# A gated cross-attention block with routed experts: five exponentials ahead of the choice of path, and half of the first stacks' loads behind the last row store

**Trace summary.** The page is one execution under the profiler, slowest core; times in us unless marked ns, Lnnn a source line. Parts: engine busy times, 40 slices in busy tenths (PEclk is TensorE's granted clock), DMA queues, the critical chain, the costliest instruction groups (busy, mean ns, idle before and its releaser), DMA issues.

```text
span 648.8 us, 13079 instructions
## 1 busy us (share of the span) xinstructions
PE 625.3 (96%) x4709; PEld 447.0 (69%) x4709; DVE 411.3 (63%) x760; ACT 525.9 (81%) x866; POOL 154.6 (24%) x183
## 2 busy tenths in 40 slices
PE   5999899999999999999999999999999999999995
PEld 4888522233333333333699999999999999999995
DVE  5998502032433334245788679878788888888785
ACT  4777599999999999999655667897989979797850
POOL 4674410001200330051431300412223121414100
PEclk9999999999999999999999999999999999999998
DMA  7999907593989395741101997759777787885084
GB/s 238 282 365 331 355 11 89 59 113 35 199 225 121 45 142 89 92 136 61 54 22 43 229 307 237 261 198 294 248 247 257 246 257 240 286 273 167 24 276 134
DMA packets 75203, 118.24 MB, mean 182 GB/s; under 512 B 11172, under 2 KB 55928, under 8 KB 73976
## 3 DMA queue, kind: packets, MB, share of 16 engines
q1 hardware_dynamic: 66912, 102.38, 58.2%
q0 software_dynamic: 4416, 13.13, 6.9%
q10 hardware_dynamic: 3800, 1.79, 1.2%
HBM read 85.75 MB, written 31.52 MB: 181 GB/s over the span
## 4 chain that ended last, share of the span: by engine, by line
PE 63%; ACT 12%; DVE 12%; issue 7%; DMA 3%; SPq 1%; POOL 1%; ACTq 0%; DVEq 0%
PE pv L1912 20%; PE sc L1877 14%; PE sc L1783 12%; PE sc L2041 6%; PE pv L2041 4%; ACT h_p L1088 3%; ACT h_f L1085 3%; DVE w_p L1496 3%; ACT w_p L1039 3%; DVE h_p L1627 2%; PE mb L1783 1%; PE sc L1841 1%; ACT w_p L1045 1%; DMA w_raw<-in_L_xattn_Wv 1%; DMA w_raw<-in_L_ffn_ew 1%
## 5 line engine op out<-in xcount | busy, mean ns | idle before, releaser
L1055 ACT ACTIVATE prob<-sc 128x1024 f32<-128x1024 f32 x172 | 169.5, 1189 | 6.0 <-PE sc L1877 6.0
L1085 ACT ACTIVATE h_f<-sc,b_sb 128x256 f32<-128x256 f32 (+1 forms) x232 | 94.6, 485 | 62.4 <-issue 22.5
L1783 PE MATMUL sc<-xt_p,w_p 128*128 128x256 f32 x1104 | 141.1, 284 | 2.3 <-issue 1.0
L1783 PEld LDWEIGHTS sc<-xt_p,w_p 128*128 128x128 f32 x1104 | 133.8, 190 | 5.4 <-DVE xt_p L1144 4.0
L1877 PEld LDWEIGHTS sc<-q_stack,k_stack 48*128 48x128 f32 x512 | 45.1, 183 | 110.7 <-ACT prob L1055 60.8
L1877 PE MATMUL sc<-q_stack,k_stack 48*128 48x512 f32 x512 | 106.4, 473 | 0.5 <-ACT prob L1055 0.4
L914 POOL DMA_INDIRECT y_tok<-y_sb,y_row x36 | 57.9, 1609 | 195.8 <-DVE y_sb L1647 191.2
L1088 ACT ACTIVATE h_p<-sc,b_sb 128x256 fp32r<-128x256 f32 (+1 forms) x232 | 95.9, 503 | 0.0
L1627 DVE TENSOR_TENSOR h_p<-h_f,h_p 128x512 fp32r<-128x512 f32 x104 | 70.5, 687 | 32.6 <-ACT h_p L1088 32.5
L1912 PE MATMUL pv<-prob,v 128*17 128x512 f32 x688 | 90.3, 598 | 0.1
L1055 ACT ACTIVATE clip<-sc 128x1024 f32<-128x1024 f32 x84 | 88.4, 1192 | 1.7 <-PE sc L1877 1.7
(11 more groups left out here) (273 smaller groups left out, 671.1 us busy)
## 6 DMA issues: line engine op xcount, KB each, us to landing
w_raw<-in_L_ffn_ew SPq DMA_DIRECT2D x42, 1024.0 KB, 6.2
k_stack<-k_rows SPq DMA_DIRECT2D x36, 256.0 KB, 10.9
k_rows<-stage_p SPq DMA_DIRECT2D x24, 256.0 KB, 4.5
q_stack<-q_rows SPq DMA_DIRECT2D x36, 128.0 KB, 11.4
y_tok<-zero_t POOLq DMA_DIRECT2D x8, 512.0 KB, 22.2
w_raw<-in_L_ffn_sw SPq DMA_DIRECT2D x4, 1024.0 KB, 7.9
y_all<-y_tok SPq DMA_DIRECT2D x8, 512.0 KB, 7.9
x_in<-slot_x SPq DMA_DIRECT2D x15, 257.0 KB, 2.8
```

What stands on the lines that cost most here:

```text
L1055: nc.scalar.activation(prob_3[w % 3][u % 2][:, :, :], sc[u % 3][:, :, :], ACT.Exp, scale=SCALE).then_inc(exp_done, 1)
L1085: last = nc.scalar.activation(copy[:, m % len(ms), :], src[:, m % len(ms), :], ACT.Relu, bias=b1_sb[s % 3][:, m:m + 1])
L1783: last = mm(dst, lhs(a, k), rhs(b, k), start=(i == 0), stop=(i == len(todo) - 1))
```

**Old kernel.**

- time, median of 3 runs: 651.41 us (650.37 to 653.15)
- the profiled execution: time, span: 650.58 us, 648.8 us
- TensorE busy: 625.3 us, 96%
- ScalarE busy: 525.9 us, 81%
- VectorE busy: 411.3 us, 63%
- GpSimd busy: 154.6 us, 24%
- granted TensorE clock, mean: 0.997

**Computes.**

```
q = layernorm(x) @ Wq + bq;  k = ctx @ Wk + bk;  v = ctx @ Wv + bv       # 16 heads of 16
attn = softmax(clip(q k^T / 4, -1e4, 1e4))                               # over 1024 keys
x = x + tanh(g_xattn) * (attn v @ Wo + bo)
t = rmsnorm(layernorm(x)) * norm_weight
probs = sigmoid(t @ router_w^T); the two best of 8 experts, weights normalized to sum 1
x = x + tanh(g_ffn) * (shared MLP(t) + sum of the two experts' MLP(t))   # 256 -> 1024 -> 256, ReLU
```

**Change tried.** The last twelve pieces of `PREP` (batch 3) stood in the order K 0, K 1, TX 0, TX 1, K 2, K 3, Q 0, Q 1, V 0 to V 3; they now stand K 0 to K 3, TX 0, TX 1, V 0, V 1, Q 0, Q 1, V 2, V 3. The statistics of batches 2 and 3 move to later pieces. The maxima of K 2 and K 3 are taken behind TX 1, the last stage's low part is computed ahead of its maximum and of `check_parts`.

SP issues the first half of the first stacks two at a time from stage 8 on and the second half behind the last row store.

Scores 0 and 1 are issued behind Q 1, 2 and 3 behind V 2, then the check's product, then V 3, then score 4; the five exponentials are issued on ScalarE before it waits for the flag. The general path, which the inputs do not take, counts them and does its work afterwards.

```
-                PREP += [(n, K, 0), (n, K, 1), (n, TX, 0), (n, TX, 1), (n, K, 2), (n, K, 3), (n, Q, 0), (n, Q, 1),
-                         (n, V, 0), (n, V, 1), (n, V, 2), (n, V, 3)]
+                PREP += [(n, K, i) for i in range(4)]
+                PREP += [(n, TX, 0), (n, TX, 1), (n, V, 0), (n, V, 1), (n, Q, 0), (n, Q, 1), (n, V, 2), (n, V, 3)]
-        STATS_AT = ((0, K, 0), (1, TC, 2), (1, V, 0), (2, K, 2))
+        STATS_AT = ((0, K, 0), (1, TC, 2), (2, TC, 0), (2, V, 0))
-        CHECK_1, CHECK_2, SQUARE_W = (B - 1, Q, 0), (B - 1, V, 0), 3
+        CHECK_1, CHECK_2, SQUARE_W = (B - 1, Q, 0), (B - 1, Q, 1), 3
+        EARLY = 5
+        LATE_MAX = ((B - 1, K, 2), (B - 1, K, 3), (B - 1, TX, 1))
...
-            first = stack_loads(0, 0, stack_in[0]) + stack_loads(0, 1, stack_in[1])
+            first = stack_loads(0, 0, stack_in[0])
             for s in range(STAGES):
                 write_rows(s)
-                if s == written + 1:
+                if s == written + 2:
...
-                if s > written:
-                    for _ in range(min(3, len(first))):
+                if s > written + 1:
+                    for _ in range(min(2, len(first))):
                         load(*first.pop(0))
-            for one_load in first:
+            for one_load in stack_loads(0, 1, stack_in[1]):
                 load(*one_load)
...
+            def fast_exponential(u):
+                w = u // 2
+                act.wait_ge(scores_done, u + 1)
+                if w >= 3:
+                    act.wait_ge(pv_done, w - 2)
+                nc.scalar.activation(prob_3[w % 3][u % 2][:, :, :], sc[u % 3][:, :, :], ACT.Exp,
+                                     scale=SCALE).then_inc(exp_done, 1)
...
-                for u in range(2 * B * WS):
+                for u in range(EARLY if ready is scores_done else 0, 2 * B * WS):
...
+            for u in range(EARLY):
+                fast_exponential(u)
             act.wait_ge(flag_done, 1)
...
-                    if s == STAGES - 1:
-                        read_max(s)
-                        check_parts()
                     last = v.scalar_tensor_tensor(stage_p[s % DEEP][1][:, :], bank, bias,
                                                   stage_p[s % DEEP][0][:, :].bitcast(F32), ALU.add, ALU.subtract)
                 last.then_inc(dve_read, 1)
-                if kind in (Q, K) and s < STAGES - 1:
+                if (n, kind, j) == LATE_MAX[-1]:
+                    for at_k in LATE_MAX[:-1]:
+                        read_max(STAGED.index(at_k))
+                if kind in (Q, K) and (n, kind, j) not in LATE_MAX:
                     read_max(s)
+                    if s == STAGES - 1:
+                        check_parts()
...
-                if PREP[f] == (B - 1, V, 1):
+                if PREP[f] == (B - 1, Q, 1):
+                    for u in range(2):
+                        pair_scores(u, scores_done)
+                if PREP[f] == (B - 1, V, 2):
+                    for u in range(2, 4):
+                        pair_scores(u, scores_done)
                     pe.wait_ge(consts_set, 1)
                     pe.wait_ge(wo_split, 1)
                     pe.wait_ge(checks_done, 1)
                     mm(mb[0:1, 0:CHECKS], ones[:, 0:1], bounds[:, :], start=True, stop=True).then_inc(checks_sum, 1)
-                    for u in range(3):
+                if PREP[f] == (B - 1, V, 3):
+                    for u in range(4, EARLY):
                         pair_scores(u, scores_done)
...
-                pair_scores(3, scores_done)
+                pair_scores(EARLY, scores_done)
                 for b in range(B):
                     for s in range(WS):
                         w = b * WS + s
-                        if w + 2 < B * WS:
+                        if 0 < w < B * WS - 2:
                             scores(w + 2)
```

More of the change, by code:

```diff
@@ L1045, in w2_high @@
                 nc.scalar.activation(w2_p[s % 2][0][:, :, :], w2_raw[s % 2], ACT.Copy).then_inc(w2_hi, 1)
+            def fast_exponential(u):
[5 more added lines that the diff above has]
+                                     scale=SCALE).then_inc(exp_done, 1)
             def exponentials(ready):
-                for u in range(2 * B * WS):
+                for u in range(EARLY if ready is scores_done else 0, 2 * B * WS):
                     w = u // 2
-                    act.wait_ge(ready, u + 1)
                     if ready is scores_done:
[L1053 to L1056, removed]
+                        fast_exponential(u)
                     else:
+                        act.wait_ge(ready, u + 1)
                         if w >= 2:
@@ L1532, in slowly @@
                     dve.wait_ge(slow_step, slow[0])
+                dve.wait_ge(exp_done, EARLY)
                 slowly(v.memset(is_num[:, :, :], 1.0))
@@ L1566, in general_attention @@
                             dve.wait_ge(scores_done, u + 1)
-                            if u < 3:
+                            if u < EARLY:
                                 dve.wait_ge(slow_first, u + 1)
                             if u >= 2:
-                                dve.wait_ge(exp_done, u - 1)
+                                dve.wait_ge(exp_done, EARLY + u - 1)
                             slowly(v.tensor_scalar(clip[i][:, :, :], sc[u % 3][:, :, :], SCALE, CLAMP, ALU.mult, ALU.min))
@@ L1883, in slow_at, with pair_scores @@
                 return 1 + pair * (1 + 5 * KT - 1) + 1 + 5 * (kt - 1) + 1
-            def pair_scores(u, done):
+            def pair_scores(u, done, spent=0):
                 w, i = u // 2, u % 2
@@ L1893, in pair_scores @@
                 else:
-                    pe.wait_ge(exp_done, u - 2)
+                    pe.wait_ge(exp_done, spent + u - 2)
                 for a in range(2):
@@ L1901, in scores, with values @@
                     pair_scores(2 * w + i, scores_done)
-            def values(w, probs):
+            def values(w, probs, spent=0):
                 b, g, kt = w // WS, w % WS // KT, w % KT
@@ L1909, in values @@
                     pe.wait_ge(pv_clear, 1)
-                pe.wait_ge(exp_done, 2 * w + 2)
+                pe.wait_ge(exp_done, spent + 2 * w + 2)
                 for j in range(4):
@@ L1971, in general_attention @@
             def general_attention():
-                u = 0
+                pe.wait_ge(exp_done, EARLY)
                 for b in range(B):
@@ L1992, in general_attention @@
                         for u in (2 * (b * WS + s), 2 * (b * WS + s) + 1):
-                            pair_scores(u, slow_first if u < 3 else scores_done)
+                            pair_scores(u, slow_first if u < EARLY else scores_done, EARLY)
                         if b * WS + s == B * WS - 1:
                             turn_x(0)
-                        values(b * WS + s, prob)
+                        values(b * WS + s, prob, EARLY)
                     if b < B - 1:
```

**Predicted.** The attention was taken to run at ScalarE's pace, so an earlier unbroken start counts in full: 1.9 us at exponential 6 plus 0.1 for TensorE's earlier start, from 651.41 to 649.4 us (648.6 to 650.2); overall range 647.2 to 651.4.

**Outcome.** Faster: a run takes 0.52% less time than it did.

The changed kernel takes 648.31 us (median of 13 runs, 647.69 to 650.52), the kernel before on the same chip 651.41 (13 runs, 649.93 to 655.36): ratio 0.9948, 95% interval 0.9931 to 0.9965, 3.1 us less. Run twice more, on two other occasions, it gave 647.93 against 650.64 (0.9957, 0.9941 to 0.9972) and 648.17 against 650.28 (0.9961, 0.9947 to 0.9976). So the gain is 2.1 to 3.1 us where the forecast had 2.0. Set against the forecast's base of 651.41, the three gains stand for 648.3, 648.7 and 649.3. The profiled execution took 647.78 with a span of 646.0.

What follows compares the result with a forecast made beforehand.

Steps and rivals of the forecast that it cites:

- What bounds the kernel: Attention: from its first exponential it goes at ScalarE's pace, so an attention starting earlier ends earlier by as much.
- Both waits for row stores go: ScalarE's stages before the attention: reordered loads let K 2,3 land by 65 and Q 2,0 by about 66, before they are wanted.
- Statistics and GpSimd's norm: Preparation: statistics of batches 2 and 3 move later, norm ends near 62.7, wanted about 63.7; charged nothing.
- The rival on the slow side: Batch 3's normalized rows from GpSimd come too late and delay transposes and scores; up to 655, chance 0.06.
- The size: Start of the steady attention: exponential 6 at 78.4, not 80.30, so 1.9 us earlier, with bounds 1.2 to 2.3.
- The last Q product: End of preparation on TensorE: waits for DVE's low parts behind two K low parts, starts at 67.1.
- The check's product: TensorE, behind scores 2 and 3: scores at 0.45 each put it at 73.0, 0.44 later than before.
- Values 0: First values product on TensorE: 3.06 us behind V 3, at 76.9, 1.3 earlier than before.
- The flag's load on ScalarE: Behind five exponentials in program order: taken as hidden because the sequencer runs ahead, 0.3 us kept for the range.
- more: Rival: Q product at 66.3 as DVE doesn't wait for the reordered K parts; 3.0 off, 648.4, chance 0.14.
- Stores stay late: Rival: DMA engines are full, so the stage of Q 3,1 still starts near 70.5; 650.4, chance 0.10.
- absorbed: Rival: the attention starts earlier but something further on keeps its hour; 651.4, chance 0.07.

Runs made afterwards that it cites:

- longer_v3: The changed kernel with V 3's product of the last batch worked three times over; 651.57 us, ratio 1.0015 to the kernel before.
- loads_only: The kernel before with only the new order of SP's loads of the first stacks; ratio 0.9994 to the kernel before.
- old_loads: The changed kernel with the old order of SP's loads, three behind each store; ratio 0.9992 to the kernel before.
- old_stats: The changed kernel with the row statistics at the places of the kernel before; 648.38 us, ratio 0.9973 to the kernel before.
- three_ahead: The changed kernel with three scores and exponentials ahead of the flag, not five; 648.56 us, ratio 0.9963 to the kernel before.
- none_ahead: The changed kernel with three scores but no exponential ahead of the flag; 651.61 us, ratio 1.0019 to the kernel before.
- none_busy: none_ahead with V 3's product worked twice over, 1.2 us more for TensorE; 650.99 us, ratio 1.0014 to the kernel before.

**Why the prediction was right, step by step.**

- *What bounds the kernel.* Right. From exponential 6 on the attention's end is set: 2.73 us there became 2.79 at the attention's end. ScalarE does stop again later, but those six pauses are the same in both kernels. longer_v3 shows the same in the other direction, 2.4 for 2.4 in the trace.
- *Both waits for row stores go.* Right, and shown to be the loads' doing: they are gone in loads_only and one of them is back in old_loads.
- *Statistics and GpSimd's norm.* Right: 62.2 against a forecast of 62.7, a cover of 0.8 where I had 1. The rival on the slow side had nothing to stand on. But the move was charged at nothing, and old_stats shows it worth 0.3.
- *The size.* The chain was the forecast's, but it ran 0.8 us ahead of it, and the 2.73 lies outside the 1.2 to 2.3 that the prediction gave as bounds. Four terms were mis-sized, by 0.2 to 0.3 each, all on the same side. All times here are from the first Q.
  - The last Q product was forecast at 41.7 (67.1 - 25.37) and came at 41.45. It did wait for DVE as forecast: the transposes' low parts came behind two low parts of K and ended at 66.20, and the product started 0.14 later, the same step as before (65.00 + 0.68 = 65.68, then 65.82). What the forecast lacked is that DVE got there 0.3 earlier; with the old places of the statistics the product comes at the forecast's 41.7 (old_stats: 41.72). So this term is the move of the statistics, put at nothing.
  - The check's product, forecast at 47.6, came at 47.19. A score takes 0.33 back to back and not the 0.45 that it costs beside ScalarE's pace, so four scores no longer held the check; DVE's bounds did, which ended at 71.71 + 0.23 = 71.94, 0.14 in front of it. three_ahead, with one score fewer in front, had the check at the same 47.18.
  - V 3, forecast at 48.5, came at 47.78: it follows the check by 0.59 and not by 0.83.
  - Values 0, forecast at 51.5, came at 50.67, 2.89 behind V 3 and not 3.06. Exponential 6, forecast at 53.0, came at 52.20, so 2.73 earlier than before and not 1.9.

```profile
64.91 1.29 DVE L1196 TENSOR_TENSOR xn_p<-sc,xn_p 128x512 fp32r<-128x512 f32 x2
...
71.71 0.23 DVE L1252 TENSOR_TENSOR bounds<-by_head,q_max 128x64 f32<-128x64 f32 x1
```

- *The flag's load on ScalarE.* It did not run ahead. The flag was written at 72.89 + 0.14 = 73.03, ScalarE waited for score 4 to 74.58, and its load ran only then:

```profile
L1110 ACTq TENSOR_LOAD <-flag x1: 493/493/493, 74.6 to 74.6; - x1
```

  In longer_v3 exponential 4 started at 77.06 and the load at 77.1; in three_ahead, with no exponential waiting, it ran at 73.0. It cost nothing, because exponential 5 was behind exponential 4 in any case and exponential 6 waited for score 6. The margin was small: in old_loads the load took 0.80 us and not 0.49, and exponential 5 started 0.16 us late behind it. The Trainium skill, "Advanced Engine Details and Errata", sections Sequencer Loop and Engine Queue Depths, has the sequencer push engine instructions into a queue of 8 and read on to control instructions; as I applied it in the prediction, ScalarE should have loaded the flag with five exponentials queued. The traces do not bear that out for an instruction that waits for a semaphore: my reason for the zero was wrong, and the first of the two bounds that I kept (a load when exponential 4 has started) is what happened.
- *Against the rivals.* The first measurement, 648.31, lies outside the forecast's own 648.6 to 650.2 and at the rival "more", 648.4; by the gains of the other two, 648.7 and 649.3, the forecast holds. The mechanism of "more" is not what happened: it had the Q product 0.8 earlier, with DVE not waiting for the K parts, and the product came 0.3 earlier and behind those parts. That the first time fell on its figure is luck in part: the forecast's chain was 0.8 too long by four terms of its own, and the gain between two medians ran from 2.1 to 3.1 over the three occasions. "Stores stay late" and "absorbed" did not come; what loads_only shows in its time, 0.1 for 1.16 in the trace, is the nearest to the second.

**What to carry to other kernels.**

When a start-up chain gives way to a steady pace, find the first instruction behind which the waits are the same in both kernels, and date it; in the traces here each edit was worth what it moved that instruction, and a head start on the other engine beyond that was worth little (the fourth and fifth exponential 0.3 us in the traces). Take a queue's loads from between stores whose buffers the next stage waits for, when the data loaded is wanted later. For an instruction that follows its like back to back, take the start-to-start time and not the duration or the spacing under another engine's pace, and then ask again what holds the next step. Do not put a moved piece of work at nothing because its reader has time to spare: the engine that it leaves gets on earlier too. Four small terms of 0.2 to 0.3 us were 0.8 of a gain of 2.8.

**What the hardware showed that I had not expected.**

- TensorE at half clock: idle stretches of up to 0.96 us around two short groups, busy 1.43 and 1.04 us of two windows of 2 us, and the granted clock went to 0.50 for some 6 us in none_ahead; the changed kernel, busy 1.66 and 1.21 us in the same two windows, stayed at 1.00, and so did none_busy, busy 1.43 and 1.91. A start that TensorE waits for can cost more than the wait: the attention's end came 1.5 us later in none_ahead's trace than in none_busy's. The rows of the changed kernel:

```profile
72.00:74.00 2.00, 1.66 (x14) 1.36 (x12) 1.17 (x4) 1.90 (x3) 0.87 (x1) 1.00 0.98 282
74.00:76.00 2.00, 1.21 (x9) 0.43 (x12) 1.18 (x2) 1.42 (x2) 1.92 (x2) 1.00 0.96 234
```

- A register load on ScalarE stays behind an exponential that waits for its scores (74.6 and 77.1 us, in each case with that exponential's start), while TensorE's own load ran during V 3's product (73.1 in the changed kernel, V 3 until 74.1).
- A bias transfer of 128 KB behind the attention landed 5.2 to 5.6 us after the attention's end in twelve of fourteen executions of these kernels, and 6.1 and 6.3 us in the other two: a scatter of up to a microsecond on the way to the end, half of the forecast effect.
